# First similarity of a four-layer kernel: input in four loads, layer norm by halves and chunks in the same block, all chunks transposed first, ternary scales in two operations

### Which function is being tuned?

```python
def _layernorm(x, axis=-1, eps=1e-05):
    m = jnp.mean(x, axis=axis, keepdims=True)
    v = jnp.var(x, axis=axis, keepdims=True)
    return (x - m) / jnp.sqrt(v + eps)

def _L0_xattn_ref(visual_features, text_features, Wv, bv, Wt, bt):
    EPS = 1e-08
    v = jnp.einsum('bsd,hd->bsh', visual_features, Wv) + bv
    t = jnp.einsum('bsd,hd->bsh', text_features, Wt) + bt
    dots = jnp.einsum('bih,bjh->bij', v, t)
    vn = jnp.linalg.norm(v, axis=-1)
    tn = jnp.linalg.norm(t, axis=-1)
    denom = jnp.maximum(vn[:, :, None] * tn[:, None, :], EPS)
    return dots / denom

w_scale = jnp.maximum(jnp.mean(jnp.abs(W)), 1e-05)      # of each of ten ternary weights

x = x + _L0_xattn_ref(_layernorm(x, axis=-1), ctx_768, L0_xattn_Wv, L0_xattn_bv, L0_xattn_Wt, L0_xattn_bt)
x = x + _L0_ffn_ref(_layernorm(x, axis=-1), ...)
...
```

### What was edited?

- `start` loads `X` in four DMAs, one per chunk with a semaphore each, and doesn't wait for them. The loads of the context move to the next block, behind the small weights and ahead of the ternary ones.
- The call of `layernorm` and the small block ahead of it are gone: their work is in the block of the similarity. VectorE takes the statistics and the variance of the first eight tiles, then of the last eight, and normalises by chunks; ScalarE takes the root by halves.
- TensorE turns (transposes) chunk 0, projects chunk 0, turns chunk 1, takes the lengths of chunk 0, turns chunk 2, projects chunk 1, turns chunk 3, and only then takes the products of chunk 0. The transposes use banks 4 to 7, as do the products. From there on the order is products, lengths of the next chunk, projection of the one after it, where it was projection, products, lengths.
- ScalarE's sums of the ternary weights begin with chunk 2 and no longer with chunk 1, so that eight and no longer seven of the ten come behind the last root.
- The ten scales take one multiplication by a row of factors, which GpSimd writes, and one maximum, where they took ten operations of one column each.

```diff
--- before.py
+++ after.py
@@ -110,16 +110,14 @@
 def start(K):
 
     nc, a = K.nc, K.a
-    loaded, id0, blank0 = K.sem("start_loaded"), K.sem("start_ident"), K.sem("start_blank")
+    id0, blank0 = K.sem("start_ident"), K.sem("start_blank")
+    K.x_in = [K.sem(f"start_x{c}") for c in range(NC)]
+    rows = a["x"].rearrange("b (h p) d -> p (b h) d", p=P)
     with nc.Block() as block:
         @block.sync
         def _(sp):
-            sp.dma_start(K.X[:], a["x"].rearrange("b (h p) d -> p (b h) d", p=P)).then_inc(loaded, 16)
-            load_rows(sp, K.CT, a["ctxT"], K.ctx_loaded)
-
-            sp.dma_start(K.CT[HALF_C:P, 1, :], a["ctxT"][P:DC, :]).then_inc(K.ctx_loaded, 16)
-
-            sp.wait_ge(loaded, 16)
+            for c in range(NC):
+                sp.dma_start(K.X[:, c * TPC:(c + 1) * TPC, :], rows[:, c * TPC:(c + 1) * TPC, :]).then_inc(K.x_in[c], 16)
 
         @block.vector
         def _(dve):
@@ -393,32 +391,52 @@
         lim, cos = sb("lim", [P, TPC, S]), sb("cos", [P, 2, TPC, S])
         loaded = K.sem("l0x_loaded")
 
-        def load(sp):
-            load_rows(sp, wv, a["L0_xattn_WvT"], loaded)
-            load_rows(sp, wt, a["L0_xattn_WtT"], loaded)
-            sp.dma_start(bv[:], a["L0_xattn_bv"].rearrange("(p a) -> p a", a=1)).then_inc(loaded, 16)
-            sp.dma_start(bt[:], a["L0_xattn_bt"].rearrange("(p a) -> p a", a=1)).then_inc(loaded, 16)
-            ternary.load(sp)
-            back.load(sp)
-            sp.wait_ge(loaded, 80)
-            sp.wait_ge(K.ctx_loaded, 48)
+        xn, small, share = sb("xn", [P, 2, TPC, D]), sb("small", [P, 6, NT]), sb("share", [P, NW])
+        mean2, dif, var, std, rstd, nmr = (small[:, n, :] for n in range(6))
+        HALF = NT // 2
+        var_ok, std_ok, xn_ok, t_done, t_read, share_ok = (K.sem("l0x_" + n) for n in ("var", "std", "xn", "tdone", "tread", "share"))
+
+        proj, sides, norms, roots, recips, dots, limited, cos_ok, added, summed, total = (
+            K.sem("l0x_" + n) for n in ("proj", "sides", "norms", "roots", "recips", "dots", "limited", "cos", "added", "summed", "total"))
         with nc.Block() as block:
-            @block.vector
-            def _(dve):
-                ternary.zero_missing_rows(dve)
-        layernorm(K, "ln0x", load)
-
-        proj, sides, norms, roots, recips, dots, limited, cos_ok, added, summed, total, scaled = (
-            K.sem("l0x_" + n) for n in ("proj", "sides", "norms", "roots", "recips", "dots", "limited", "cos", "added", "summed", "total", "scaled"))
-        SHARED = NC - 1
-        with nc.Block() as block:
+            @block.sync
+            def _(sp):
+                load_rows(sp, wv, a["L0_xattn_WvT"], loaded)
+                load_rows(sp, wt, a["L0_xattn_WtT"], loaded)
+                sp.dma_start(bv[:], a["L0_xattn_bv"].rearrange("(p a) -> p a", a=1)).then_inc(loaded, 16)
+                sp.dma_start(bt[:], a["L0_xattn_bt"].rearrange("(p a) -> p a", a=1)).then_inc(loaded, 16)
+                load_rows(sp, CT, a["ctxT"], K.ctx_loaded)
+                sp.dma_start(CT[HALF_C:P, 1, :], a["ctxT"][P:DC, :]).then_inc(K.ctx_loaded, 16)
+                ternary.load(sp)
+                back.load(sp)
+
+            @block.gpsimd
+            def _(pool):
+                for i, (_, rows, cols) in enumerate(TERNARY):
+                    last = pool.memset(share[:, i:i + 1], 1.0 / (rows * cols))
+                last.then_inc(share_ok, 1)
+
             @block.tensor
             def _(pe):
+                def turn_rows(c):
+                    pe.wait_ge(xn_ok, TPC * (c + 1))
+                    if c >= 2:
+                        pe.wait_ge(t_read, KD * (c - 1))
+                    for k in range(KD):
+                        for j in range(TPC):
+                            last = pe.transpose(bank[4 + c % 2 * KD + k][:, j * P:(j + 1) * P], xn[:, c % 2, j, k * P:(k + 1) * P], K.ident[:])
+                        last.then_inc(t_done, 1)
+
                 def project(c):
-                    if c:
+                    if c == 0:
+                        pe.wait_ge(loaded, 80)
+                    else:
                         pe.wait_ge(sides, 4 * c)
+                    pe.wait_ge(t_read, KD * (c + 1))
                     for k in range(KD):
                         pe.matmul(bank[0][:], wv[:, k, :], XT[:, k, ds(c * CH, CH)], start=k == 0, stop=k == 1)
+                    if c == 0:
+                        pe.wait_ge(K.ctx_loaded, 48)
                     pe.matmul(bank[1][:], wt[:, 0, :], CT[:, 0, ds(c * CH, CH)], start=True, stop=False)
                     pe.matmul(bank[1][:], wt[0:HALF_C, 1, :], CT[0:HALF_C, 1, ds(c * CH, CH)], start=False,
                               stop=True).then_inc(proj, 1)
@@ -435,6 +453,8 @@
 
                 def products(c):
                     pe.wait_ge(recips, c + 1)
+                    if c < 2:
+                        pe.wait_ge(t_read, KD * (c + 3))
                     if c:
                         pe.wait_ge(limited, TPC * c)
                     for j in range(TPC):
@@ -448,21 +468,36 @@
                         last = pe.matmul(bank[4 + c % 2 * 2 + b][:, i * S:(i + 1) * S], vT[:, c % 2, j * P:(j + 1) * P],
                                          tT[:, c % 2, b * S:(b + 1) * S], start=True, stop=True)
                     last.then_inc(dots, 1)
+                turn_rows(0)
                 project(0)
+                turn_rows(1)
                 lengths(0)
+                turn_rows(2)
+                project(1)
+                turn_rows(3)
                 for c in range(NC):
-                    if c + 1 < NC:
-                        project(c + 1)
                     products(c)
                     if c + 1 < NC:
                         lengths(c + 1)
+                    if c + 2 < NC:
+                        project(c + 2)
                 pe.wait_ge(roots, NC)
                 pe.wait_ge(summed, NW)
                 pe.matmul(bank[2][:, 0:NW], K.ones[:], sums[:], start=True, stop=True).then_inc(total, 1)
 
             @block.scalar
             def _(act):
-                for c in range(NC):
+                def root_var(h):
+                    w = slice(h * HALF, (h + 1) * HALF)
+                    act.wait_ge(var_ok, h + 1)
+                    act.activation(std[:, w], var[:, w], ACT.Sqrt).then_inc(std_ok, 1)
+
+                def copy_rows(c):
+                    for k in range(KD):
+                        act.wait_ge(t_done, KD * c + k + 1)
+                        act.activation(XT[:, k, c * CH:(c + 1) * CH], bank[4 + c % 2 * KD + k][:], ACT.Copy).then_inc(t_read, 1)
+
+                def both_sides(c):
                     act.wait_ge(proj, c + 1)
                     if c >= 2:
                         act.wait_ge(norms, c - 1)
@@ -471,13 +506,27 @@
                     act.activation(sq[:, c % 2, 1, :], bank[1][:], ACT.Square, bias=bt[:]).then_inc(sides, 1)
                     act.activation(vT[:, c % 2, :], bank[0][:], ACT.Identity, bias=bv[:]).then_inc(sides, 1)
                     act.activation(tT[:, c % 2, :], bank[1][:], ACT.Identity, bias=bt[:]).then_inc(sides, 1)
-                    if c:
-                        ternary.sum(act, c - 1, sums, summed)
+
+                def root(c):
                     act.wait_ge(norms, c + 1)
                     if c >= 2:
                         act.wait_ge(recips, c - 1)
                     act.activation(norm[:, c % 2, :], bank[2][:, 0:2 * TPC], ACT.Sqrt).then_inc(roots, 1)
-                for i in range(NC - 1, FRONT_TERNARY):
+                root_var(0)
+                copy_rows(0)
+                root_var(1)
+                both_sides(0)
+                copy_rows(1)
+                root(0)
+                copy_rows(2)
+                both_sides(1)
+                copy_rows(3)
+                root(1)
+                for c in range(2, NC):
+                    both_sides(c)
+                    ternary.sum(act, c - 2, sums, summed)
+                    root(c)
+                for i in range(NC - 2, FRONT_TERNARY):
                     ternary.sum(act, i, sums, summed)
                 for i in range(FRONT_TERNARY, NW):
                     back.sum(act, i, sums, summed)
@@ -491,10 +540,53 @@
                         dve.wait_ge(limited, TPC * (c - 1))
                     dve.reciprocal(rn[:, c % 2, :], norm[:, c % 2, :]).then_inc(recips, 1)
 
+                o = K.dve_order
+
+                def arrived(h):
+                    for c in range(2 * h, 2 * h + 2):
+                        dve.wait_ge(K.x_in[c], 16)
+                        for j in range(TPC):
+                            o.mark(token_stats(K, dve, c * TPC + j))
+                    o.wait(dve)
+
+                def variance(h):
+                    w = slice(h * HALF, (h + 1) * HALF)
+                    me, mo, ve, vo = (K.stats[:, w, i] for i in (1, 4, 2, 5))
+                    o.mark(dve.tensor_tensor(mean2[:, w], me, mo, ALU.add))
```

(36 more changed lines are left out.)

### What does the profiler show before the change?

The page is one execution under the profiler, slowest core; times in us unless marked ns, Lnnn a source line. Parts: engine busy times, 40 slices in busy tenths (PEclk is TensorE's granted clock), DMA queues, the critical chain, the costliest instruction groups (busy, mean ns, idle before and its releaser), DMA issues. The chain is left out here.

```text
span 1679.2 us, 28447 instructions
## 1 busy us (share of the span) xinstructions
PE 1436.1 (86%) x9255; PEld 1137.2 (68%) x9255; DVE 985.6 (59%) x2396; ACT 793.9 (47%) x1920; POOL 604.3 (36%) x807
## 2 busy tenths in 40 slices
PE   4698999699999999959699997884877569999995
PEld 3477888577777777735477675463544459989885
DVE  3768888855555555559666655445775624334342
ACT  2543444465555555448665654432757333333331
POOL 0137999463343443330264442000102622222222
PEclk9789999899999999989799999897888679999998
DMA  8000023319500000010000001005003821111110
GB/s 279 20 13 20 23 98 112 99 57 291 143 2 1 2 2 1 1 38 1 16 1 1 2 1 56 20 1 220 36 1 101 281 80 52 47 52 48 53 45 6
DMA packets 67340, 97.47 MB, mean 58 GB/s; under 512 B 7792, under 2 KB 56832, under 8 KB 66176
## 3 DMA queue, kind: packets, MB, share of 16 engines
q1 hardware_dynamic: 61920, 82.94, 15.8%
q0 software_dynamic: 5280, 12.74, 2.3%
HBM read 61.86 MB, written 35.63 MB: 58 GB/s over the span
## 5 line engine op out<-in xcount | busy, mean ns | idle before, releaser
L1325 POOL TENSOR_SCALAR XT<-XT,l1x_rs 128x256 f32<-128x256 f32 x256 | 117.7, 478 | 191.5 <-DVE l1x_rs L1209 191.5
L2502 PE MATMUL bank<-l3x_wd,CT 128*128 x624 | 146.4, 389 | 9.2 <-issue 8.7
L1213 DVE TENSOR_REDUCE l1x_nmax<-bank 128x2 f32<-128x512 f32 x128 | 87.4, 684 | 109.9 <-PE bank L1035 109.9
L1152 ACT ACTIVATE XT<-bank,l1x_nmax 128x256 f32<-128x256 f32 x256 | 118.8, 471 | 68.5 <-DVE l1x_nmax L1213 68.5
L2490 PEld LDWEIGHTS bank<-XT,l3x_qw 128*128 128x128 f32 x1248 | 148.0, 195 | 3.5 <-issue 0.9
L2490 PE MATMUL bank<-XT,l3x_qw 128*128 128x128 f32 x1248 | 148.4, 278 | 1.0 <-issue 0.5
L2502 PEld LDWEIGHTS bank<-l3x_wd,CT 128*128 128x128 f32 x624 | 117.8, 194 | 28.6 <-issue 13.3
L1047 PE MATMUL bank<-ident,XT 128*128 128x128 f32 x768 | 120.7, 280 | 7.5 <-DVE l2x_pt L1220 3.5
L759 DVE SCALAR_TENSOR_TENSOR X<-bank,l0f_gates,X 128x256 f32<-128x256 f32 x288 | 118.9, 473 | 0.7 <-PE bank L683 0.7
L1047 PEld LDWEIGHTS bank<-ident,XT 128*128 128x128 f32 x768 | 84.6, 140 | 41.3 <-issue 20.7
L1220 DVE COPY l1x_pt<-bank 128x512 f32<-128x512 f32 x128 | 87.8, 686 | 30.8 <-PE bank L1047 30.8
(11 more groups left out here) (526 smaller groups left out, 3887.3 us busy)
## 6 DMA issues: line engine op xcount, KB each, us to landing
slots<-blank SPq DMA_DIRECT2D x9, 1987.5 KB, 22.2
l3x_wu<-in_L_ffn_W SPq DMA_DIRECT2D x8, 1024.0 KB
l3x_wd<-in_L_ffn_W SPq DMA_DIRECT2D x8, 1024.0 KB
XT<-slots SPq DMA_DIRECT2D x39, 132.5 KB, 2.1
l0f_wu<-in_L_ffn_upT SPq DMA_DIRECT2D x18, 128.0 KB, 2.2
l0f_wd<-in_L_ffn_downT SPq DMA_DIRECT2D x18, 128.0 KB, 2.4
X<-in_x SPq DMA_DIRECT2D x1, 2048.0 KB, 8.2
l0x_later<-in_L_xattn_W_f1T SPq DMA_DIRECT2D x1, 2048.0 KB
```

Of the source, the lines that this page charges most:

```text
L1152: act.activation(pr[n % 3][:, i, q, :], sc[(2 * n + i) % 3][:, q * S:(q + 1) * S], ACT.Exp, bias=nmax[:, n % 3, i, q:q + 1], accum_out=sum ...
L1213: dve.tensor_reduce(nmax[:, n % 3, i, :], sc[(2 * n + i) % 3][:].rearrange("p (q s) -> p q s", q=QT), AX, ALU.max, negate=True).then_inc(m ...
L1325: pool.tensor_scalar(t, t, rs[:, n % 3, i, q:q + 1], 1.0, ALU.mult, ALU.mult).then_inc(norm_ok, 1)
L2502: last = pe.matmul(y_b[i % 2][:, 0:D], hT[i % 2][:, m, :], wd[:, ds(e * HT + m, 1), :].rearrange("p a n -> p (a n)"), start=m == 0, stop=m ...
```

### What were the times without the change?

| | |
|---|---|
| time, median of 3 runs | 1681.1 us (1678.39 to 1681.11) |
| time of the profiled execution | 1681.9 us |
| its span | 1679.2 us |
| mean granted TensorE clock | 0.931 of full speed |
| PE busy | 1436.1 us (86%) |
| DVE busy | 985.6 us (59%) |
| ACT busy | 793.9 us (47%) |
| POOL busy | 604.3 us (36%) |

### Did it help?

New time over old: 0.9941, so faster.

The changed kernel takes 1669.63 us (median of five runs, 1667.6 to 1671.31); the kernel before takes 1679.79 us beside it (five runs, 1677.87 to 1681.11). The ratio is 0.9941, with a 95% interval of 0.993 to 0.9952: 10.2 us, or 0.6%, faster. The profiled execution took 1667.6 us, with a span of 1665.9 us and a mean granted clock of 0.929.

A forecast was written before the change was run, and what follows sets the result against it. Bounds: serial waits until the first projection, TensorE until 60.7 us, then VectorE's chain. 14 us earlier, less the transposes, left 10.5; 1 for the clock dip and 0.5 for scales made 12, so 1669 us, range 1663 to 1675.

The forecast's parts named there:

- the serial start: Before the first projection: X issued at 0.80 us, statistics at 10.47, transposes at 19.47 and projection at 27.12 wait in series.
- The first projection's end: First stage, projection of chunk 0: waiting for the context, it ends at about 17 us instead of 31, 14 us earlier.
- the context could land some us later: Loads ahead of the first projection: a context landing some us later than assumed would move everything by as much.
- The transposes and copies: Before the first projection: the first half's statistics counted at about 7 us, chunk 0 normalised at 10, transposed and copied at 13.
- Transposes between TensorE's tasks: Behind the first projection: three transposed chunks cost 4.9 us, of which 1.4 fill an old gap before the lengths.
- a spared dip of the clock: Projection of chunk 1, 5.55 us at clock 0.69 where 4.1 is usual: 1 us counted, spared or only moved left open.
- The rest of the chain: From the products of chunk 0 to the last statistics: no gain or loss counted in the sum.
- The ternary sum moved behind the last root: End of the first stage: the extra sum, about 2.1 us, stays hidden behind the last products and statistics.
- The scales: End of the first stage, behind the last statistics: two operations save 0.5 us of 0.73.
- The way to the other side: Next sublayer: TensorE's denser, earlier start draws longer low-clock stretches costing over 12 us, kernel 1685 us; slower by over 0.2% given 0.02.

### Why was the prediction right, and which term was too large?

The change was forecast to save 12 us, with 1669 us for the kernel; it saves 10.2 us (ratio 0.9941, interval 0.993 to 0.9952) and takes 1669.63 us. In the trace the stage with the change ends 9.9 us earlier, at 64.28 us instead of 74.14.

**The main cause.** The first projection is done 11.1 us earlier (ScalarE first uses it at 19.93 us instead of 31.02), because it now waits only for one chunk, the small weights and the context. The larger part comes from the one block with its halves and chunks: with this and X still in one load, the statistics began only at 9.26 us, yet that first use was at 23.38 us, 7.6 us earlier than before, the stage ended 7.9 us earlier (66.21), and the kernel measured 0.9926 of before (interval 0.9909 to 0.9943). The four loads brought the first use a further 3.5 us forward and the end of the stage 1.9. With the early statistics alone, and the layer norm still a block of its own, the kernel did not get faster (ratio 0.9996, interval 0.9981 to 1.0011): TensorE had the last chunk transposed at 21.66 us and then stood at the barrier until 26.38, because SyncE was issuing ternary loads in that block until 25.85. With early statistics and those issues moved one block on, the projection started at 23.00 us and the kernel was 4.0 us faster than before (ratio 0.9976, interval 0.9965 to 0.9988). The order inside the one block matters too: with all transposes ahead of the first projection its stage ended at 68.3 us, with transposes between projections and lengths at 64.3.

**What I argued of the serial start** (load, statistics, transposes, projection, one after another) was right as a description, but it left out what held the projection next, SyncE's issues under the barrier. For the kernel with the early statistics alone the same argument gave 1674 us, and it took 1678.88 against 1678.29 of the kernel before beside it. In the change the point did no harm, because no barrier stands between the layer norm and the first projection any more; that the sum came out without it is luck.

**The first projection's end, forecast at about 17 us (14 us earlier), came at 19.93 (11.1 us earlier).** This term was too large by 2.9 us, and it is the step that missed; that the context could land some us later had been named as the way to lose them. The transposes and copies were forecast almost rightly (13 us; the projection starts at 13.44). But its first four matmuls took 3.36 us where they took 1.96 before, 0.86 us from one to the next and not 0.43, and the context was complete only at 17.6 us. The two are not to be added: with TensorE kept busy ahead, the matmuls took 1.95 us, and TensorE then waited 4.07 us for the context, so that nothing was won. The wait for the context sets this end. The context was not late because of the ternary loads behind it: with these held back TensorE started on it at 17.68 us all the same, against 17.72. The Trainium skill's "DMA: Bandwidth & Descriptors" (Queues, rings and completion order) says that each DMA engine takes up the descriptors of a ring in order, though a later one may finish its write before an earlier one; that the loads behind the context did not delay it agrees with this.

The wait ends on a load that the projection doesn't read. The context comes in three loads on one semaphore. The two that the projection reads had landed at 12.9 and 15.3 us, before the first four matmuls were through at 16.80, and the third, a second copy of 64 rows for later use, landed at 17.6. By an estimate from these times a semaphore of its own for the third would have saved the 0.93 us of waiting here, and some 2.5 of the 4.07 us with TensorE kept busy ahead, where the second load had landed at 16.0 us and the third at 18.5; no run tried it. The queue moved 236 GB/s from 12 us to 17.6 and 404 from 17.7 to 19.9. The small weights and the biases, issued ahead of the context, had landed by 10.8 us, so that they don't explain the lower rate; why it was low is open.

**Transposes between TensorE's tasks, forecast at +3.5 us net with a separate 1 us won by a spared dip of the clock:** together that is +2.5 us, and the trace has +1.7 (10.37 us from the first projection's use to the products of chunk 0, 8.63 before). The transposes of chunk 1 (1.10 us) fitted whole into the gap ahead of the lengths, which shrank from 1.35 us to 0.33; those of chunks 2 and 3 added 1.7 and 0.9 us, 2.6 in all where 3.5 was counted. The forecast took a quarter of 6.57 us for a chunk, 1.64, while at the fast pace a chunk's transposes take 1.10. This error makes up for 0.8 of the 2.9 us of the first projection, which is luck. The dip was not spared but moved: the granted clock was 0.69 at 34.1 to 39.65 us before and is 0.62 at 22.95 to 27.4 us now. The second projection takes 4.6 us instead of 5.5, close to the 1 us counted, but for another reason: the dip began ahead of it and fell in part on the transposes of chunk 2.

**The rest of the chain** was forecast as unchanged and is, within 0.1 us. The ternary sum moved behind the last root stays hidden, with TensorE's matmul over the sums finished by about 62.2 us and the last statistics at 63.7. The scales save 0.4 us where 0.5 were forecast.

**The way to the other side,** a dense early start paid for by low clock in the next sublayer, was named with 1685 us and did not come: that sublayer got 0.7 us longer (from the end of the stage to its last activation 242.6 us instead of 241.9). But the mechanism is real and of the size of the effects in question. With X in one load the stage ended 1.9 us later than in the changed kernel, at 66.2 us, yet the sublayer behind took 238.4 us instead of 242.6, and the kernel measured 0.9926 of before where the changed one measured 0.9941, with intervals that overlap. So the stage gains from the four loads, and no gain of them in the time of the kernel has been shown. How far the end of that sublayer, in one trace each, goes with the times is seen across the kernels (us; the measured change is the ratio applied to 1679.8):

| kernel | stage ends | last activation of the next sublayer | against before | measured |
|---|---|---|---|---|
| before | 74.1 | 316.0 | | |
| early statistics alone | 75.0 | 317.2 | +1.2 | -0.7 |
| and ternary loads issued a block later | 71.1 | 311.4 | -4.6 | -4.0 |
| changed, all transposed first | 68.3 | 309.6 | -6.4 | one run |
| changed, TensorE kept busy ahead | 68.9 | 307.3 | -8.7 | -8.7 |
| changed | 64.3 | 306.9 | -9.1 | -9.9 |
| changed, ternary loads held back | 64.0 | 306.6 | -9.4 | one run |
| changed, X in one load | 66.2 | 304.6 | -11.4 | -12.4 |

### What carries over to other kernels?

A block ends only when its slowest engine is through, and an engine that issues many DMAs counts: before bringing work forward inside a block, look at when SyncE's last issue ends, and move issues that the block does not need behind the barrier. Loading earlier and computing by chunks pays up to the next input that lands last, so follow each operand of the first dependent operation to its landing before summing up the gain, and look whether its wait counts a load that it doesn't read. And judge a saving of a few microseconds ahead of dense TensorE work at the end of that work, not at the end of its own stage, since the clock behind it can add or take back as much.

### What did the runs show of the hardware?

- SyncE needs 0.4 to 0.6 us for the issue of most loads, but 9.91 us for the issue of one of 128 KB with several MB still on their way (at 9.23 us in the changed kernel). With only the three loads of 1 MB just ahead of it on their way, the same issue took 2.57 us, at 19.11 us in the kernel that held the ternary loads back. An issue is no fixed cost when much is queued ahead of it.
- The half-megabyte loads of the context, which fill 64 partitions each, landed 2.4 and 2.3 us behind the load ahead of them; the 1 MB load of a ternary weight behind them, which fills 128, landed 2.5 us behind the last of them (20.2 us). The number of partitions is one difference between them, and no run changed it alone.
- TensorE's slow pace can stand without a mark in the granted clock of its window: from 13.4 us to 16.8 in the changed kernel the profile gives 1.00, while the matmuls follow at 0.86 us instead of 0.43. With TensorE busy from 3.4 us on, the same matmuls came at the fast pace. Behind an idle stretch of 4.07 us in that kernel the granted clock was 0.50, the lower of the two levels (1.2 GHz), although TensorE was busy throughout the windows from 19.9 us to 27.4. The Trainium skill's "TensorE: Matmul & The Clock Gate" (Part 1) states that throttled is the default state and that activity releases the throttle; the slow matmuls behind an idle TensorE, their fast pace behind a busy one and the 0.50 behind the wait agree with it. In the next sublayer, however, 12 us of unbroken busy time ran at 0.50 as well (88.3 to 100.3 us), and what decides on it was not settled here.
- In two kernels whose first stages end 2 us apart, TensorE did 51 and 67 matmuls in the 12 us that begin 24 us behind that end. With 40 transposes ahead of all else, the stage ended 4.6 us later than in the changed kernel, but the last activation of the next sublayer came only 0.4 us later; 24 to 28 us behind the end of the stage the granted clock was 0.83 there and 0.50 in the changed kernel.
